# Layer one's weights, constants and shared gate network prepared inside layer 0 and the typed experts; the blocks end without POOL's drain

## The diff under test

The tensors that layer one's prelude fills are allocated once for the program. Layer 0 loads the 17 small weights and constants, and POOL copies the first token of each sequence to `x10`. The typed experts load x1 into `x1t`, clear and fill POOL's constants, make DVE's constants ahead of their first tile, and evaluate the shared half of the gate network, with the biases, behind their last tile. In layer one, the prelude keeps the gather of the typed experts' first tokens, the rest of the gate network and the table of weights; an Exp on a constant runs first on ACT. All blocks are opened with `no_gpsimd_drain=True`. The core of the diff:

```diff
-            typed_experts(nc, sb, pb, sem, ident, type_of_tile, xs_dram, eo_dram, cwt[:, 0:B_WO], cwt[:, B_WO:B_SWI])
+                           type_slot, xs_dram, x1_dram, cwt, cws, cwo, b2, ln2, prep, x_loaded, w_loaded, rows_cleared)
+            typed_experts(nc, sb, pb, sem, ident, ones, tri, hmask, low_part, type_slot, type_of_tile, x1_dram, x1t, xs_dram, eo_dram,
+                          cwt[:, 0:B_WO], cwt[:, B_WO:B_SWI], cws, cwo, ln2, prep)
         reuse_semaphores()
-        biases = (sb("b1", [E * KF, P]), sb("b2", [P, E * D]), sb("ln2", [P, 2]), sb("w2", [P, E * FF]), sb("w1", [P, E * FF]))
-        layer_one(nc, a, sb, pb, sem, ident, ones, tri, hmask, low_part, type_slot, x1_dram, x1t, eo_dram, v_dram, rows_dram,
-                  cws, cwo, expert_of_tile, row_of_tile, row_low, row_high, biases)
+        biases = (b1, b2, ln2, sb("w2", [P, E * FF]), sb("w1", [P, E * FF]))
+        layer_one(nc, a, sb, pb, sem, ident, ones, hmask, type_slot, x1t, eo_dram, v_dram, rows_dram,
+                  cws, cwo, prep, expert_of_tile, row_of_tile, row_low, row_high, biases)
         experts(nc, sb, pb, sem, ident, expert_of_tile, row_of_tile, row_low, row_high, rows_dram, y_dram, biases)
         combine(nc, sb, sem, x1t, y_dram, out)
...
                 sp.dma_start(cwt[:], a["cw"][:, 0:B_SWI, :]).then_inc(wo_loaded, 16)
+                for dst, src in ((prep.wraw[:], a["w_qkv"]), (prep.lng[:], a["ln1_g"]), (prep.lnb[:], a["ln1_b"]),
+                                 (prep.g1[:], a["g1"]), (prep.g2[:], a["g2"]), (prep.quad[:], a["quad"]), (prep.wo[:], a["w_o"]),
+                                 (prep.bo[:], a["b_o"].to_broadcast([P, D])), (ln2[:], a["ln2c"]), (prep.gw[:], a["gate_w"]),
+                                 (prep.gbias[:], a["gate_b"].to_broadcast([P, E])), (prep.c[:], a["rconsts"]),
+                                 (prep.trashi[:], a["tags"].rearrange("(c p) t -> p c t", p=P)),
+                                 (prep.bcol[:, 0:1], a["b_qkv"][0:1, 0:D].rearrange("o p -> p o")),
+                                 (prep.bcol[:, 1:2], a["b_qkv"][0:1, D:2 * D].rearrange("o p -> p o")),
+                                 (prep.bvr[:], a["b_qkv"][0:1, 2 * D:3 * D].to_broadcast([P, D])),
+                                 (b2[:], a["m_b2"].to_broadcast([P, E * D]))):
+                    sp.dma_start(dst, src).then_inc(wo_loaded, 16)
                 for b in range(NB):
                     store(b)
-                sp.wait_ge(wo_loaded, 32)
+                sp.wait_ge(wo_loaded, 16 * 19)
                 sp.wait_ge(x1_stored, 16 * NB)
...
                     pool.wait_ge(x1_made, p + 1)
+                    if p == 0:
+                        pool.tensor_copy(prep.x10[:], x1[:, 0, :])
                     for s in (2 * p, 2 * p + 1):
...
+                for i in range(NB):
+                    sp.dma_start(x1t[:, i * SB:(i + 1) * SB, :], x1_dram[i * W:(i + 1) * W, :].rearrange("(u p) d -> p u d", p=P))\
+                        .then_inc(xt_loaded, 16)
                 rolled(sp, step, TT, U, 2)
+                sp.wait_ge(xt_loaded, 16 * NB)
                 for q in range(R):
...
+            @block.gpsimd
+            def _(pool):
+                pool.memset(none[:], 0.0)
+                pool.memset(half[:], -0.5).then_inc(halfed, 1)
+                pool.wait_ge(halfed, 1)
+                pool.memset(vs[:], 0.0).then_inc(ones_made, 1)
+                pool.wait_ge(ones_made, 1)
+                pool.tensor_copy(vs[:, :, :, HG, :].rearrange("p u b (g c) -> p (u b) g c", g=HG)[:, :, :, 0:HG],
+                                 quad[:, None, None, :].to_broadcast([P, SB * BT, HG, HG]))
 
...
+                def gate_first():
+                    pe.wait_ge(a_made, TT)
+                    pe.wait_ge(c_made, TT)
+                    pe.wait_ge(g_low, 1)
+                    for n, z in enumerate((pa[0], pc[0])):
+                        for k in range(KF):
+                            w, o = n * KF + k, z[:, k * B:(k + 1) * B]
+                            nc.tensor.matmul(o, cws[:, w, 0], xh[:], start=True, stop=False)
+                            nc.tensor.matmul(o, cws[:, w, 0], xl[:], start=False, stop=False)
+                            last = nc.tensor.matmul(o, cws[:, w, 1], xh[:], start=False, stop=True)
+                        last.then_inc(g_z, 1)
+
+                def gate_second(n):
+                    pe.wait_ge(gh_made, n + 1)
+                    for k in range(KF):
+                        last = nc.tensor.matmul(py[1][:, n * B:(n + 1) * B], cwo[:, n * KF + k], h[:, n, k * B:(k + 1) * B],
+                                                start=(k == 0), stop=(k == KF - 1))
+                    last.then_inc(g_summed, 1)
+
+                def sums_of_biases():
+                    pe.wait_ge(xT_made, TT)
+                    pe.wait_ge(spread_made, 1)
+                    pe.wait_ge(gslot_made, 1)
+                    nc.tensor.matmul(pT[0][:, 0:NT], spread[:], gslot[:], start=True, stop=True).then_inc(rows_summed, 1)
+                    pe.wait_ge(y_made, TT)
+                    pe.wait_ge(lnb_made, 1)
+                    pe.wait_ge(offs_made, 1)
+                    nc.tensor.matmul(py[0][:, 0:2], wraw[:, 0:D], lnb2[:], start=True, stop=True)
+                    nc.tensor.matmul(py[0][:, 2:4], wraw[:, D:2 * D], lnb2[:], start=True, stop=True)
+                    nc.tensor.matmul(py[0][:, D:2 * D], lnbc[:], wraw[:, 2 * D:3 * D], start=True, stop=True)
+                    nc.tensor.matmul(py[0][:, 2 * D:2 * D + E], offs[:], gw[:], start=True, stop=True).then_inc(b_summed, 1)
+
+                def turn_bias():
+                    pe.wait_ge(bnat_made, 1)
+                    nc.tensor.matmul(pT[1][:, 0:2], perm[:], bnat[:], start=True, stop=True).then_inc(b_turned, 1)
...
 
+                nc.tensor.transpose(py[0][:, 0:B], x10[:], ident[:]).then_inc(g_turned, 1)
                 turn(0, 0, 0)
                 turn(0, 1, 1)
+                pe.wait_ge(g_low, 1)
...
                 rolled(pe, step, TT, U, 1)
+                gate_first()
+                sums_of_biases()
+                gate_second(0)
+                turn_bias()
+                gate_second(1)
...
+                act.wait_ge(g_turned, 1)
+                act.activation(xh[:], py[0][:, 0:B], ACT.Copy).then_inc(g_high, 1)
                 for t in range(2):
...
                 rolled(act, step, TT, U, 0)
+                for n, z in enumerate((pa[0], pc[0])):
+                    act.wait_ge(g_z, n + 1)
+                    act.activation(h[:, n], z[:], ACT.Relu).then_inc(gh_made, 1)
+                act.wait_ge(g_summed, 2)
+                act.activation(gT[:, 1:3].rearrange("p j b -> p (j b)"), py[1][:, 0:2 * B], ACT.Copy)
...
+                def constants_made():
+                    nc.vector.tensor_reduce(quarter[:], ident[:].rearrange("p (t k) -> p k t", k=BT), AX, ALU.add)\
+                        .then_inc(part_made, 1)
+                    nc.vector.tensor_reduce(tile_of[:], ident[:].rearrange("p (t k) -> p t k", k=BT), AX, ALU.add)
+                    nc.vector.tensor_copy(slotf[:], type_slot[:, 0:1]).then_inc(part_made, 1)
+                    nc.vector.tensor_copy(lnb2[:], lnb[:].to_broadcast([P, 2]))
+                    nc.vector.tensor_copy(lnbc[:], lnb[:].to_broadcast([P, P])).then_inc(lnb_made, 1)
+                    dve.wait_ge(part_made, 2)
+                    nc.vector.tensor_copy(spread[:].rearrange("p (k s) -> p k s", k=BT),
+                                          quarter[:, :, None].to_broadcast([P, BT, S])).then_inc(spread_made, 1)
+                    nc.vector.tensor_scalar(gslot[:], tile_of[:], slotf[:, 0:1], None, ALU.mult).then_inc(gslot_made, 1)
+                    nc.vector.tensor_copy(offs[:], gbc[:, 1:2].to_broadcast([P, P])).then_inc(offs_made, 1)
...
+                    nc.vector.tensor_scalar(gwm[:], gw[:], gbc[:, 0:1], None, ALU.mult)
+                    nc.vector.tensor_copy(trib[:], tri[:])
+                    nc.vector.tensor_copy(oneb[:], ones[:])
+                    nc.vector.tensor_copy(trash[:], trashi[:, :, 1]).then_inc(trash_made, 1)
+                    nc.vector.tensor_scalar(wide[:], c[:, C_W:C_O], -1.0, float(E), ALU.mult, ALU.add).then_inc(wide_made, 1)
+                    dve.wait_ge(trash_made, 1)
+                    nc.vector.tensor_scalar(part[:], trash[:, 0:1], -float(2 * T), None, ALU.add).then_inc(trash_made, 1)
+                    dve.wait_ge(wide_made, 1)
+                    nc.vector.tensor_scalar(base[:], wide[:], float(T + P), None, ALU.mult)
+                    nc.vector.tensor_scalar(run[:], wide[:], float(T + P), None, ALU.mult)
...
+                dve.wait_ge(g_high, 1)
+                nc.vector.tensor_tensor(xl[:], py[0][:, 0:B], xh[:].bitcast(F32), ALU.subtract).then_inc(g_low, 1)
+                constants_made()
                 rolled(dve, step, TT, U, 1)
...
+                dve.wait_ge(rows_summed, 1)
```

(167 more changed lines are left out.)

117 lines of the change are left out of this document (10 added, 107 removed).

## What the kernel has to compute

```python
def _L1_cond_ref(hidden_states, type_label, wi, wo, swi, swo, g1, g2):
    x = hidden_states
    s0 = _dense(x, swi[0], swo[0])          # _dense: relu(x @ wi_) @ wo_
    s1 = _dense(x, swi[1], swo[1])
    h = relu(einsum('bsd,bdf->bsf', x, wi[type_label]))
    eo = einsum('bsf,bfd->bsd', h, wo[type_label])
    gate_in = concatenate([eo[:, 0], s0[:, 0], s1[:, 0]], axis=-1)
    w = softmax(relu(gate_in @ g1) @ g2, axis=-1)[:, :, None, None]
    return eo * w[:, 0] + s0 * w[:, 1] + s1 * w[:, 2]
...
x = x + _L0_ffn_ref(_L0_cond_ref(x, ...), ...)
x = x + _L1_ffn_ref(_L1_cond_ref(x, ...), ...)   # attention, then top-2 of 8 experts with FF 512
```

## Baseline

| what | before |
|---|---|
| median of the timed runs | 745.14 us |
| the profiled execution, its own time / its span | 744.97 us / 743.2 us |
| PE (TensorE) busy | 569.9 us (77%) |
| DVE (VectorE) busy | 401.8 us (54%) |
| ACT (ScalarE) busy | 385.1 us (52%) |
| POOL (GpSimd) busy | 344.9 us (46%) |
| mean DMA rate over the span | 73 GB/s |

### Its profile

The page is one execution under the profiler, slowest core; times in us unless marked ns, Lnnn a source line. Parts: engine busy times, 40 slices in busy tenths (PEclk is TensorE's granted clock), DMA queues, the critical chain, the costliest instruction groups (busy, mean ns, idle before and its releaser), DMA issues. The chain is left out here.

```text
span 743.2 us, 18327 instructions
## 1 busy us (share of the span) xinstructions
PE 569.9 (77%) x5420; PEld 441.1 (59%) x5429; DVE 401.8 (54%) x1362; ACT 385.1 (52%) x790; POOL 344.9 (46%) x395
## 2 busy tenths in 40 slices
PE   1688889675999336999999999967506999999900
PEld 0234554344999335566666666645405999999800
DVE  6138998941333211345776677665352566556514
ACT  0236776763666002466646655552105888888600
POOL 1264777731000103243486677644542777777700
PEclk9999999956999756999999999985556999999955
DMA  9600011112221580011022112202011222222147
GB/s 279 236 0 1 30 43 36 58 39 70 70 68 57 144 280 14 4 43 45 24 59 59 54 43 59 59 23 53 29 58 44 74 74 68 72 73 75 49 130 212
DMA packets 78359, 54.09 MB, mean 73 GB/s; under 512 B 25832, under 2 KB 71856, under 8 KB 77888
## 3 DMA queue, kind: packets, MB, share of 16 engines
q1 hardware_dynamic: 65728, 35.47, 16.7%
q0 software_dynamic: 6432, 13.25, 5.3%
q10 hardware_dynamic: 6112, 4.29, 1.8%
HBM read 30.36 MB, written 22.62 MB: 71 GB/s over the span
## 5 line engine op out<-in xcount | busy, mean ns | idle before, releaser
L1916 POOL DMA_INDIRECT y_dram<-x_y,x_to x72 | 72.3, 1005 | 37.1 <-DVE x_y L2026 35.4
L1151 POOL DMA_INDIRECT rows_dram<-u_row,u_slots x64 | 63.3, 988 | 53.3 <-DVE u_slots L1788 37.1
L1954 PE MATMUL x_py<-w,x_h 128*128 x576 | 76.2, 275 | 0.1
L2015 DVE TENSOR_SCALAR x_h<-x_pc,x_bT 128x128 f32<-128x128 f32 x144 | 43.9, 346 | 49.7 <-PE x_pc L1942 49.5
L1954 PEld LDWEIGHTS x_py<-w,x_h 128*128 128x128 f32 x576 | 70.0, 192 | 0.3 <-issue 0.3
L1249 PE MATMUL u_py<-u_hh,cwo 128*128 128x512 f32 x128 | 64.1, 595 | 0.0
L1984 ACT ACTIVATE x_held_w<-w 128x512 f32 x72 | 45.3, 630 | 32.1 <-PEq L1042 22.0
L1469 ACT ACTIVATE u_hh<-u_pz 128x512 f32<-128x512 f32 x64 | 36.8, 596 | 36.4 <-PE u_pz L1241 36.1
L1991 ACT ACTIVATE x_h<-x_pa,x_bT 128x128 f32<-128x128 f32 x144 | 45.3, 364 | 12.5 <-PE x_pa L1942 12.0
L1942 PE MATMUL x_pa<-x_xT,x_held_w 128*128 128x128 f32 x288 | 44.8, 279 | 0.0
L1942 PE MATMUL x_pc<-x_xT,x_held_w 128*128 128x128 f32 x288 | 44.8, 279 | 0.0
(11 more groups left out here) (326 smaller groups left out, 1469.1 us busy)
## 6 DMA issues: line engine op xcount, KB each, us to landing
x_xs<-rows_dram SPq DMA_DIRECT2D x72, 65.0 KB
w<-in_mw SPq DMA_DIRECT2D x2, 2048.0 KB, 12.5
f_y<-y_dram SPq DMA_DIRECT2D x16, 256.0 KB, 3.8
cwt<-in_cw SPq DMA_DIRECT2D x1, 2560.0 KB
xs_dram<-zero SPq DMA_DIRECT2D x1, 2304.0 KB, 16.7
e_xs<-xs_dram SPq DMA_DIRECT2D x36, 64.0 KB, 1.8
eo_dram<-e_y SPq DMA_DIRECT2D x36, 64.0 KB, 1.6
x_dram<-x SPq DMA_DIRECT2D x8, 256.0 KB
```

The lines of the kernel that those rows point to most:

```text
L1151: pool.indirect_dma_start(rows_dram, bass.IndirectOffsetOnAxis(ap=slots[:, q, k, u:u + 1], axis=0), row[:, q, k, u, :], None).then_inc(sen ...
L1916: pool.indirect_dma_start(y_dram, bass.IndirectOffsetOnAxis(ap=to[t % R][:], axis=0), y[:, t % R, :], None).then_inc(sent[t % R], 16)
L1954: last = nc.tensor.matmul(py[q][:, 0:D], h[:, q, k * P:(k + 1) * P], w2[:, bass.ds(e * FF + k * D, D)], start=(k == 0), stop=(k == KF - 1))
L2015: last = nc.vector.tensor_scalar(h[:, q, k * P:(k + 1) * P], pc[q][:, (k - KH) * P:(k - KH + 1) * P], bT[:, bass.ds(e * KF + k, 1)], 0.0, ...
```

## Measured

New time over old: 0.9589, so faster.

The changed kernel takes 715.1 us (714.04 to 716.46, 8 runs) against 745.31 us before (743.51 to 749.41, 8 runs), a ratio of 0.9589 with a 95% interval of 0.9568 to 0.9609. The profiled execution after took 717.77 us, with a span of 716.1 us; the spans of the two profiled executions differ by 27.1 us.

The account below looks back on a forecast made before the run. Nothing heavy bounds the kernel where the change acts: layer one's prelude is a chain of short steps. 745 - 25 (prelude) + 9.5 (typed experts) - 3 (drain) = 726.5, given as 727 us, range 717 to 737.

Parts of the forecast that it names:

- the one on the drain: At the block ends: leaving out POOL's drain gains 3 us for all blocks together; part of the 9.8 us gap is landing and barrier.
- The prelude: Layer one's start, to the pipeline's first product: cut from 37 us to about 12 us, a gain of 25 us.
- the gather at 4 to 8 us: Layer one's prelude: the gather with its landing stays, 4 to 8 us because 4 MB of expert weights are issued beside it.
- The chain behind the gather: Layer one's prelude: one transpose with its copy, 0.7 us, and the 5.6 us less the table load, 4.4 us.
- 2.5 us for DVE's constants: Typed experts' start: turned first tokens and 5.5 us of constants keep DVE until about 182, so 2.5 us are lost.
- 2 us for the load of x1: Typed experts: the 2 MB of x1 ahead of the seventh tile's load may cost 2 us.
- The 18 us that the forecast feared: Typed experts: x1 load starves them, TensorE's clock falls, 18 us more; with a slow gather 749 us; slower given 0.03.
- The shared gate behind the last tile: Typed experts' end: 24 and 16 matmuls with three evictions, about 6 us, 1 us hidden behind the last store: 5 us.

## Review

### Why the prediction was right or wrong

The forecast was 727 us, between 717 and 737, and the kernel takes 715.1 us. The direction was right and the moved preparation was sized well. The step that failed is the one on the drain: "I count 3 us for all blocks together". It is 14 us, and this is the main cause of the difference from the forecast: with nothing but the drains left out, the kernel of before went from 748.28 to 732.67 us, a ratio of 0.9809, 14 us of 745. The missing 11 us are nearly the whole way from 727 to 715.1 us.

The measured 30 us have two causes of about the same size. With the preparation moved and all drains kept, the ratio is 0.9786, 16 us. With the drains left out and nothing moved, it is 0.9809, 14 us. Their product is 0.960; both together measured 0.9589.

**The gaps between the blocks.** The forecast saw the 9.8 us between layer one's last scatter and the next block's matmul, called a part of it landing and barrier, and with 3 us for the drains of all blocks it left most of the gap to those two, without a number for either. The trace of before had the number against that. The tile view of the scatter's indices, for the kernel before:

```profile
L1151 POOL DMA_INDIRECT rows_dram<-u_row,u_slots x64: 955/972/1298, 368.5 to 551.0; - x64
...
DMA to landing us min/median/max: 2.3/2.4/4.2
```

A scatter lands 2.4 us after its issue, at the median, of which 0.97 us is the instruction itself. So some 1.4 us of landing were left behind the instruction's end, and the landing could not be most of a gap of 9.8 us. Without the drains the gap is 1.8 us; behind the routed experts it went from 7.7 to 1.8 us and behind layer 0 from 4.4 to 1.7 us. The sum is 16.6 us. Every one of these blocks still waits on the semaphores of its own scatters, so their landing is part of the gaps that are left.

The Trainium skill, Perfetto Trace Analysis, "DMA Instruction — SWDGE (GPSIMD)", says that a traced end of such an instruction is the end of descriptor generation and not of the movement; the trace agrees, with the instruction at its end after 0.97 us and the data landed after 2.4 us.

**What came back.** The semaphore-clearing barrier ahead of layer one drains POOL too. While the blocks drained, layer 0's 32 indirect DMAs had been dealt with at layer 0's own end, for 2.7 us on the path, and the barrier found nothing to drain. Without this, the step to layer one grew by 2.6 us in the kernel of before and from 1.2 to 4.1 us in the changed one. With the drain put back in the typed experts alone it fell to 1.4 us. So what was saved behind layer 0 was only moved, and the gain is that behind layer one and behind the routed experts. The forecast didn't see this term. 16.6 less about 2.8 us are the 13.8 us that the drains were worth in the traces.

**The prelude.** The forecast left 12 us of 37, a gain of 25 us; from the block's first issue to the first product measured are 14.1 us of 37.6, a gain of 23.5 us. It put the gather at 4 to 8 us because of the weights loaded beside it; it took 7.0 us, and with the weight loads held back until it had landed 2.6 us. The chain behind the gather was put at 0.7 + 4.4 = 5.1 us and took 6.3 us. The forecast took its price from the kernel before, where some 50 matmuls stood just ahead (271.3 to 282.9 us) and the granted clock was 0.79 on this stretch (282.9 to 288.5 us); with them moved away and TensorE idle for 12 us ahead of it, it was 0.50, and the same six matmuls took 1.65 us instead of 0.94 us. The Trainium skill, DMA: Bandwidth & Descriptors, "SWDGE vs HWDGE vs iDMA", states that the DMA engines serve queues fed by software and by hardware in turn, round-robin. The trace agrees in so far as the gather got slower beside the loads and yet landed before them (7.0 us after its issue, the loads 10.1 us after theirs, at the median); no run here shows the order within an engine.

**The typed experts' start.** The forecast charged 2.5 us for DVE's constants and 2 us for the load of x1. The stage grew by 3.1 us, but not in that way: DVE began its first tile 4.9 us after the block's first load, 4.8 us before the change, so the constants cost nothing: they ran while DVE would have waited for TensorE's first product. TensorE ran longer at its lower clock level at the start (up to the first result the granted clock was 0.52, where it had been 0.61), and the first result came 1.1 us later. The load of x1 was put at 2 us. The tile whose load stood behind it came 1.3 us late (an interval of 3.23 us that had been 1.89 us); two later intervals were 0.1 and 0.5 us longer (2.15 and 2.55 us, from 2.01 and 2.03 us), and their cause wasn't traced. The 18 us that the forecast feared, a clock that falls because x1 starves the stage, didn't come: from 179.5 to 247.2 us the granted clock was 1.00.

**The tail.** The shared gate behind the last tile was put at 5 us. The step from the last `e_y` to layer one grew by 7.1 us, of which 2.7 us are the drain, so 4.4 us are the gate. Prelude, start and tail together are 23.5 - 3.1 - 4.4 = 16.0 us; 15.5 us had been forecast. That these agree to 0.5 us is partly luck: the prelude gained 1.5 us less than forecast, the start and the tail lost 2.0 us less, and 2.5 us had been charged for constants that cost nothing.

**What stays open.** The drain's time isn't a plain rate per indirect DMA: with twice as many in the routed experts, half of them small, it took 1.9 us instead of 5.9 us, and what sets it isn't known. Layer one, the routed experts and the final sum were together 3.7 us longer in the profiled execution after. This wasn't traced to a cause; such stretches also vary between executions of the same code.

### What to carry to other kernels

Look at the time between the last instruction of one block and the first of the next, and subtract the landing that the trace gives for the last DMA; what is left is the block's exit, and it is charged once for every block. Where an engine has a fixed duty at a block's end, such as POOL's drain behind indirect DMAs, leave it out where this engine finishes last, if the block waits on the semaphores of its own DMAs anyway, and keep it where the engine is idle and something later would make up for it. When a prelude has been cut to one small gather, don't issue megabytes beside it that are needed much later: holding them back until it had landed was worth 4.4 us in the trace here.

### What the runs showed of the hardware

The drain of POOL behind indirect DMAs took 2.7 us behind 32 of them, 5.9 us behind 72 and 8.0 us behind 97, which is 82 to 84 ns for each. It isn't a plain rate: with 169 since the last drain it took 8.6 us, and with 144, half of them of 16 rows and issued back to back with the others, 1.9 us. An all-engine barrier that clears semaphores contains such a drain: it took 2.6 to 2.9 us longer when 32 indirect DMAs had not been drained before.

A gather of 64 KB took 2.6 us from its issue to its use alone, and 7.0 us beside two loads of 2 MB issued 0.8 and 0.4 us ahead of it.
